# A graph and feed-forward network on one core: one-column clearing, degrees from a row of ones, a folded adapter, and token tiles stationary in four products

## The chip, the cores and the metric

One core of a Trainium2 chip runs the program. The metric is the device time in microseconds (us) of one launch, as the median over runs. A profiled execution has its own time, which stands beside its span. Engines: PE (TensorE), DVE (VectorE), ACT (ScalarE), POOL (GpSimd), SP (which issues most of the loads).

## What is computed

`x` has 1250 tokens of 768 features; 20000 edges `src -> dst` carry weights. Each of four blocks adds to `x` a function of `layernorm(x)`. The change touches the first two:

```
# block 1: adapter and two graph layers
h = relu(x @ Wd + bd) @ Wu + bu + x                 # Wd 768 x 24, Wu 24 x 768
h = relu(gcn(h, W1, b1)); h = gcn(h, W2, b2)        # hidden size 256
# gcn: x = x @ W; deg = segment_sum(ew, col) + 1; dinv = rsqrt(deg)
#      out = segment_sum(dinv[row] * ew * dinv[col] * x[row], col) + dinv^2 * x + b

# block 2: router bits, attention, feed-forward, low-rank adapters
q, k, v = xa @ wq.T + bq, xa @ wk.T + bk, xa @ wv.T + bv      # 12 heads of 64
o = softmax(q k / 8) v @ wo.T + bo
h = x + bits[:, 0] * o
out = h + bits[:, 1] * (gelu(ln(h) @ fc1.T + b1) @ fc2.T + b2)
out = out + sum over 3 of sel_k * (out @ lra_down_k.T) @ lra_up_k.T
```

Block 3 is a graph attention network, block 4 a mixture of eight experts; the change leaves them alone.

## The kernel before

Tokens stand in ten tiles of 125. A feature-major array `[128, k, 1250]` (F0, F1) holds 128 features on the partitions; a token-major one (`xt`, `t0`) holds 125 tokens. All products are f32 save the one-hot ones (bf16) and a few in attention.

**The adjacency loop** (PE from L668, DVE from L1396, ACT from L1102) fills the dense weight matrix `r10` and the counts. The 1250 destinations are cut into 50 buckets of 25. For a bucket, PE clears the three banks of a set by products with a row of zeros over 512 columns (L674), then runs turns: in a turn DVE builds two one-hot pairs (L1405: sources, L1407: destinations times 1 and three parts of the weight), each in its own buffer, and PE multiplies them (L679). DVE waits for PE to be done with a buffer (`pair_used`), PE for DVE (`pair_hot`). A product of one column closes the set (L684). ACT moves the counts out of the set (`n_taken`); DVE sums the three weight parts into `r10` in `take_weights` (L1386), one bucket late, and PE waits for both before it clears that set again. `hot_src` has 125 x 10 columns and 4 spare ones, which are zero.

Beside this, by a written order: after bucket 6, 11, ... 46 and after the last one, `turn_counts(t)` (L615 to L630) transposes the counts of a tile in three groups of 4, 4 and 2 blocks and sums its degrees by ten products with a column of ones (L626, 20 rows in the trace); DVE takes the layer norm's statistics of `x` in buckets 5 to 14 (L1416), ACT the root after bucket 15, and from bucket 17 on, every third bucket, `turn_row` (L632 to L640) transposes a normalised tile into `f0`. The two banks `up` go round between these turns.

**The adapter** (L697 to L704): a job is a product with one stationary weight tile and three chunks of 417, 417 and 416 columns (`job`, L527 to L543). One job gives the 24 rows of `Wd`, ACT applies ReLU, six jobs give the 768 rows of `Wu`, and DVE adds bias and residual into `f1` (L1445). The first layer's products (L720) then take token tiles of `f1` as stationary and `W1` as moving operand, 256 columns.

**Jobs that go back to rows**: the values, the attention output, the second feed-forward product and the low-rank up product use `jobs_back` (L596): jobs in pairs with the weights stationary, an evacuation into `ys`, then 60 transposes in groups through `up` (`back`, L548), and DVE adds or copies them into token-major rows (L1516, L1318). L1612 is the evacuation of the masked ones, L1641 the last residual. `masked_back` multiplies by the router's masks before the transposes, feature-major. Weights are streamed by SP into two slots `wsl`, one load a job; a load waits for the job that used its slot (`load`, L415 to L424). `tile_bank` (L708) is the other form, which the graph layers use: a ring of six banks, a token tile stationary, 384 columns moving (L739), `tile_done` and `tile_used` between PE and DVE. After the attention output and after the second feed-forward product, `rows_to_features` (L570 to L584) turns rows back.

Of the kernel before, what the change touches and what calls it, by code (L numbers as in the profile page):

```python
# [26 lines left out]
P = 128  # L27
# [29 lines left out]
GH = 256  # L57
RING = 6
# [18 lines left out]

def counts_turned_after(n):

    return n // 5 - 1 if n % 5 == 1 and n > 5 else None  # L80


def row_turned_after(n):

    return (n - 17) // 3 if n >= 17 and (n - 17) % 3 == 0 and n <= 44 else None


def turns_after(n):

    return sum(3 * (counts_turned_after(i) is not None) + 2 * (row_turned_after(i) is not None) for i in range(n))  # L90
# [37 lines left out]
def repeat(eng, n, per):  # L128
# [10 lines left out]
    for t, by in per:  # L139
# [5 lines left out]
        "adapter": (7, 0), "pair": (2, 0), "pairs3": (6, 0), "pairs3_back": (6, 18),  # L145
# [81 lines left out]
def build(nc, A, out):  # L227
    ctx = ExitStack()
    with ctx:
        def sb(name, shape, dt=F32):  # L230
# [6 lines left out]
                 "row_normal", "diagonal_in", "deg_done", "deg_ready", "deg_root", "root_inverted", "gcn_w_in", "gcn_w2_in",  # L237
                 "tile_done", "tile_used", "g_summed", "g_rows",
# [23 lines left out]
        r10 = R[0:TL, :].rearrange("p (t n) -> p t n", t=TT)  # L262
        rk = R[:, 0:KD * N].rearrange("p (k n) -> p k n", k=KD)
# [41 lines left out]
        ones = piece(16)  # L305

# [21 lines left out]
        assert at_ + 16 <= TT * N  # L328

# [60 lines left out]
        w_side = [s[0:TL, :, PER:4 * PER].rearrange("p k (q d) -> p k d q", q=3) for s in sets]  # L390
# [19 lines left out]
        def _(sp):  # L410
# [37 lines left out]
            for dst, name in ((wd[:, :, :], "wd"), (w3[:, :, :], "w3"), (wm2[:, :, :], "wm2"), (dif, "dif")):  # L448
                sp.dma_start(dst, A[name]).then_inc(S["small_in"], 16)
            for m in range(2):  # L450
# [3 lines left out]
            sp.wait_ge(S["side_done"], turns_after(45))  # L454
# [3 lines left out]
            E.skip("adapter")  # L458
            sp.wait_ge(S["tile_done"], TT)
            E.skip("pair")  # L460
            if BLOCKS > 1:
# [8 lines left out]
                stream("fc2")  # L470
                E.skip("rows")
                stream("lra_down")
                stream("lra_up")
# [50 lines left out]
        def _(pe):  # L524
# [71 lines left out]
            def jobs_back(kts, f):  # L596

                with E.loop(3, jobs=2, weights=2, units=6):
                    for s in [job(slot_w, kts, on(f)) for _ in range(2)]:
                        E.JO[s].wait(pe)  # L600
                        back(s)
                E.wait_all_out()
# [15 lines left out]
            def turn_counts(t):  # L618

                pe.wait_ge(S["n_taken"], 5 * (t + 1))  # L620
                for g, n in GROUPS:
                    bank = side_bank()
                    if g == GROUPS[2][0]:
                        pe.wait_ge(S["w_taken"], 5 * (t + 1))
                        for k in range(TT):
                            nc.tensor.matmul(bank[0:TL, 2 * P:2 * P + 1], r10[:, k, tok(t)], ones[0:TL, 0:1], start=(k == 0),  # L626
                                             stop=(k == TT - 1))
                    for j in range(n):
                        tr = nc.tensor.transpose(bank[0:TL, j * P:j * P + TL], sides[:, t % 2, g + j, :], ident[0:TL, 0:TL])
                    tr.then_inc(S["side_done"], 1)  # L630
# [37 lines left out]
            for b in range(BUCKETS):  # L668
# [4 lines left out]
                for c in range(3):  # L673
                    nc.tensor.matmul(jp[b % 2][:, c, :], zrow[:, 0:P], zrow, start=True, stop=False, skip_group_check=True)  # L674
# [13 lines left out]
                if counts_turned_after(b) is not None:  # L688
                    turn_counts(counts_turned_after(b))
                if row_turned_after(b) is not None:  # L690
                    turn_row(row_turned_after(b))
            turn_counts(TT - 1)
            pe.wait_ge(S["side_used"], side[0])
            pe.wait_ge(S["n_taken"], BUCKETS)
            pe.wait_ge(S["w_taken"], BUCKETS)

            pe.wait_ge(S["small_in"], 64)  # L697
            job(lambda s, k: wd[:, k, :], KD, on(f0), m=BOT, weights=False)
            E.wait_all_out()
# [4 lines left out]
            E.wait_all_out()  # L704
# [12 lines left out]
            for t in range(TT):  # L717
                bank = tile_bank()
                for k in range(KD):
                    mm = nc.tensor.matmul(bank[0:TL, 0:GH], f1[:, k, tok(t)], w1_part[k // 4][:, k % 4, :], start=(k == 0),  # L720
                                          stop=(k == KD - 1))
                mm.then_inc(S["tile_done"], 1)
# [20 lines left out]
            if BLOCKS > 1:  # L743
# [24 lines left out]

                pe.wait_ge(S["affine_act"], 2)
# [4 lines left out]
                jobs_back(KD, f0)  # L774
# [73 lines left out]
                E.wait_all_out()  # L848
# [31 lines left out]
                jobs_back(KD, f0)  # L880
# [4 lines left out]
                jobs_back(3, f1)  # L885
                rows_to_features()
                jobs(6, KD, f0)
                jobs_back(KD, f1)
# [113 lines left out]
        def _(act):  # L1002
# [65 lines left out]
            def staged_pairs(name):  # L1068
                with E.loop(3, jobs=2, units=6) as i:
                    for h in range(2):  # L1070
                        staged(ACT.Identity if name else ACT.Copy, name, i * 2 + h)
                    E.skip_in_loop(units=6)

# [15 lines left out]
            def counts_out(t):  # L1089
# [12 lines left out]
            for b in range(BUCKETS):  # L1102
# [5 lines left out]
                if b == 15:  # L1108
                    root(1)
# [892 lines left out]
```

## Time and profile before

| | us |
|---|---|
| runs, median of 3 | 3143.13 (3142.03 to 3149.08) |
| profiled execution, its own time | 3153.85 |
| its span | 3152.2 |
| PE busy | 2822.7 |
| DVE busy | 1087.6 |
| ACT busy | 542.4 |
| POOL busy | 383.2 |

The span runs from the first instruction to the last in one profiled execution; the 1.65 us between it and the execution's time lie around it. Busy times are sums over the span, so they say nothing of which engine the others wait for in a stage.

### The profile page before, as it was taken

How to read it: one execution, taken by the hardware profiler on the slowest of the kernel's cores; microseconds unless marked ns; L12 is line 12 of the kernel's file. 1: busy time of each engine (PE TensorE's matmuls, PEld its weight loads, DVE VectorE, ACT ScalarE, POOL GpSimd, SP SyncE). 2: the span in 40 equal slices, each digit the busy share in tenths (PEclk: the TensorE clock that was granted, in tenths of full speed). 3: DMA queues.
4: the chain of work that ended last, by engine and by line, in shares of the span. 5: the costliest groups of instructions: out<-in, count | busy, mean ns of one | idle time of the engine just before them, and what ended most of it. 6: DMA issues, size and time to landing. Idle time of an engine off the chain costs nothing.

```text
span 3152.2 us, 36868 instructions
## 1 busy us (share of the span) xinstructions
PE 2822.7 (90%) x13650; PEld 1740.0 (55%) x13651; DVE 1087.6 (35%) x2229; ACT 542.4 (17%) x924; POOL 383.2 (12%) x291
## 2 busy tenths in 40 slices
PE   7899999999999999998889999999998599999970
PEld 5667585555554444444455565555555477777750
DVE  6666413200036665543331238107322301000006
ACT  0111110311112333330110114003102111111111
POOL 0000000000004666671000000000000000000012
PEclk8576799999999999999899979999999799999995
DMA  2000201110100000002001220000003331122234
GB/s 70 1 1 1 51 11 25 47 35 30 30 25 1 1 1 1 1 1 69 15 25 37 78 45 25 5 0 15 15 0 128 142 155 65 35 111 114 115 116 141
DMA packets 30173, 140.69 MB, mean 45 GB/s; under 512 B 7748, under 2 KB 12351, under 8 KB 27215
## 3 DMA queue, kind: packets, MB, share of 16 engines
q1 hardware_dynamic: 18592, 88.61, 7.8%
q0 software_dynamic: 11488, 50.84, 5.6%
q8 instruction: 59, 0.97, 0.1%
q14 instruction: 34, 0.28, 0.0%
HBM read 115.32 MB, written 25.66 MB: 45 GB/s over the span
## 4 chain that ended last, share of the span: by engine, by line
PE 80%; DVE 10%; issue 5%; ACT 2%; DVEq 1%; POOL 1%; DMA 1%; ACTq 0%; POOLq 0%; SPq 0%
PE job_banks L536 36%; PE job_banks L982 8%; PE job_banks L993 8%; PE job_banks L793 4%; PE job_banks L827 4%; PE unit_bank L844 4%; PE job_banks L679 3%; PE unit_bank L548 1%; PE job_banks L674 1%; PE job_banks L728 1%; PE job_banks L579 1%; DVE R L1525 1%; PE unit_bank L626 1%; PE job_banks L831 1%; PE unit_bank L898 1%
## 5 line engine op out<-in xcount | busy, mean ns | idle before, releaser
L536 PE MATMUL job_banks<-F,weights 128*128 128x416 f32 (+1 forms) x2244 | 806.0, 520 | 20.6 <-DVE F L1486 5.0
L536 PEld LDWEIGHTS job_banks<-F,weights 128*128 128x128 f32 x2244 | 428.1, 192 | 386.7 <-issue 383.8
L536 PE MATMUL job_banks<-R,hstage 125*128 125x417 f32 (+1 forms) x720 | 253.4, 513 | 3.9 <-DVE hstage L1656 3.9
L1525 DVE TENSOR_REDUCE R<-job_banks 125x1 f32<-125x417 f32 x360 | 194.1, 586 | 147.0 <-PE job_banks L793 146.2
L679 PE MATMUL job_banks<-hstage 125*128 125x100 bf16 x2160 | 180.2, 263 | 27.0 <-DVE hstage L1407 25.0
L536 PEld LDWEIGHTS job_banks<-R,hstage 125*128 125x128 f32 x720 | 135.5, 189 | 119.0 <-issue 119.0
L679 PEld LDWEIGHTS job_banks<-hstage 125*128 125x128 bf16 x2160 | 154.2, 130 | 78.7 <-DVE hstage L1407 66.7
L793 PE MATMUL job_banks<-R,F 64*125 64x417 f32 x720 | 167.7, 542 | 23.5 <-DVE R L1558 11.1
L982 PE MATMUL job_banks<-kstage,R 128*128 128x128 f32 x1344 | 158.7, 281 | 8.8 <-issue 7.7
L982 PEld LDWEIGHTS job_banks<-kstage,R 128*128 128x128 f32 x1344 | 157.9, 198 | 13.7 <-issue 9.5
L827 PE MATMUL job_banks<-F,R 64*125 64x417 f32 x720 | 157.6, 514 | 1.3 <-DVE R L1525 1.3
L1405 DVE TENSOR_SCALAR hstage<-iota,F 125x1250 bf16<-125x1250 f16 x216 | 118.3, 547 | 116.4 <-PE job_banks L679 96.3
L993 PE MATMUL job_banks<-R,weights 128*128 128x384 f32 x448 | 148.2, 489 | 10.5 <-ACT weights L1019 10.5
L1019 ACT ACTIVATE F<-job_banks 125x250 f32<-125x250 f32 (+3 forms) x142 | 79.3, 569 | 432.5 <-PE job_banks L684 251.1
L993 PEld LDWEIGHTS job_banks<-R,weights 128*128 128x128 f32 x448 | 84.0, 190 | 69.4 <-ACT weights L1019 13.7
L793 PEld LDWEIGHTS job_banks<-R,F 64*125 64x125 f32 x720 | 66.8, 185 | 93.3 <-DVE R L1525 41.5
L982 PE MATMUL job_banks<-kstage,F 128*128 128x128 f32 x960 | 110.8, 278 | 7.7 <-issue 7.7
L982 PEld LDWEIGHTS job_banks<-kstage,F 128*128 128x128 f32 x960 | 110.1, 194 | 11.7 <-issue 10.1
L1819 DVE COPY kstage<-job_banks 128x512 f32<-128x512 f32 x25 | 17.3, 691 | 284.3 <-PE job_banks L964 284.3
L993 PE MATMUL job_banks<-F,weights 128*128 128x384 f32 x320 | 105.9, 489 | 7.5 <-ACT weights L1019 7.5
L1160 ACT ACTIVATE ystage<-job_banks 125x834 f32<-125x834 f32 x90 | 78.0, 867 | 189.4 <-PE job_banks L831 189.0
L1836 DVE COPY ystage<-job_banks 128x384 f32<-128x384 f32 x48 | 26.8, 557 | 234.1 <-PE job_banks L993 234.1
(323 smaller groups left out, 3014.8 us busy)
## 6 DMA issues: line engine op xcount, KB each, us to landing
R<-in_down SPq DMA_DIRECT2D x4, 3072.0 KB, 11.1
R<-in_up SPq DMA_DIRECT2D x4, 3072.0 KB, 18.4
F<-in_down SPq DMA_DIRECT2D x4, 3072.0 KB, 11.2
F<-in_up SPq DMA_DIRECT2D x4, 3072.0 KB, 17.9
y_dram<-ystage POOLq DMA_DIRECT2D x24, 384.0 KB, 2.6
weights<-in_wqkv SPq DMA_DIRECT2D x18, 384.0 KB, 3.1
R<-in_gat_wt POOLq DMA_DIRECT2D x1, 4608.0 KB, 14.8
weights<-in_gat_w SPq DMA_DIRECT2D x12, 384.0 KB, 3.0
```

What stands on the lines that cost most here:

```text
L536: mm = nc.tensor.matmul(jp[s][0:m, c, 0:n], lhs(s, k), rhs(k, at, n), start=(k == 0), stop=(k == kts - 1))
L548: tr = nc.tensor.transpose(o(up[b]), x, ident[0:k, 0:k])
L679: mm = nc.tensor.matmul(sets[b % 2][:, k, 0:4 * PER], hot_src[s][:, k * TL:k * TL + P], hot_dst[s].rearrange("p q d -> p (q d)"), start=Fa ...
L793: nc.tensor.matmul(banks[0:TL, turn_bank(u, ahead) + h, 0:CW], f1[mine, hp, tok(t)], rk[mine, hp, EVEN[c]:EVEN[c] + CW], start=True, stop= ...
L827: nc.tensor.matmul(banks[0:TL, 2 * (n % 2) + h, 0:CW], rk[mine, hp, tok(kt)], f1[mine, hp, qs_], start=True, stop=False)
L844: mm = nc.tensor.matmul(up[q % 2][h * HD:(h + 1) * HD, 0:CW], xt[:, kt, hp * P + h * HD:hp * P + (h + 1) * HD], p_tile[n % HELD][:, h, :], ...
L982: mm = nc.tensor.matmul(jp[0][:, j // 4, j % 4 * P:(j % 4 + 1) * P], w_down[h][:, bass.ts(j * KD + k, P)], x_feat[:, bass.ts(k, P)], start ...
L993: mm = nc.tensor.matmul(jp[1][:, c, 0:D // 2], z_feat[:, bass.ts(k, P)], w_up[h][:, bass.ds(k * D + c * (D // 2), D // 2)], start=(k == 0) ...
L1019: return nc.scalar.activation(o, i, func, **kw)
L1160: nc.scalar.activation(p_tile[n % HELD], banks[0:TL, 2 * (n % 2):2 * (n % 2) + 2, 0:CW], ACT.Exp, scale=HD ** -0.5).then_inc(S["exp_done"], 1)
L1405: V.tensor_scalar(hot_src[s][:, 0:N], iota[0:TL, :], srcf[:, bass.ds(e, 1)], None, ALU.is_equal)
L1525: V.tensor_reduce(peaks[:, t, h, c:c + 1], banks[0:TL, bank + h, 0:CW], AX.X, ALU.max).then_inc(S["turn_used"], 1)
```

## The change

Parts in the first block: the clear is one column instead of 512. One of the spare columns of `hot_src` is 1, so the one-hot product also fills a row 125 of the set with the sums, `take_weights` takes 126 partitions, and a tile's degrees are one product with row 125 (stationary 126 partitions, one column). The 1 that is added to the degrees moves into ACT's root as its bias. The three groups of `turn_counts` follow after three different buckets; rows are turned after other buckets, and the statistics are taken earlier. `Wu` is turned and multiplied by `W1` in the loop (`fold_up_weights`, `folded`, 25 rows with the bias), so the first layer takes `f0` and, per tile, one more product with 25 rows, and the up product is gone. The down product writes three strips of 24 rows at partitions 0, 32 and 64.

In the second block: `half_rows` takes the place of `jobs_back` for all four outputs, with biases as rows (`bias_row`, `bias_out`) and masks as columns per token (`keep`). Its weights come as columns, 36 transfers issued by SP.

```diff
+ROWS_AFTER = (10, 14, 15, 20, 24, 25, 30, 35, 40, 45)
+FOLD_AFTER = (7, 8)
 def counts_turned_after(n):
-    return n // 5 - 1 if n % 5 == 1 and n > 5 else None
+    return divmod(n - 6, 5) if n > 5 and n % 5 in (1, 2, 3) else None
...
@@ sync
+            sp.dma_start(wu_rows, A["wu"]).then_inc(S["wu_in"], 16)
...
-                stream("wqkv")
-                stream("wo")
+                stream("wqkv", 0, 2)
+                for slot, n in enumerate(masked):
+                    sp.wait_ge(S[f"job_done{slot}"], n)
+                for m in range(2 * KD, 3 * KD):
+                    for part in range(2):
+                        columns(outer[part], "wqkv", m, part, 2)
+                stream("wqkv", 2, 10)
+                sp.wait_ge(S["key_done"], 4 * STEPS)
+                for m in range(KD):
+                    columns(wo_rows, "wo", m, 0)
...
@@ tensor
+            def half_rows(kts, f, weights, name, loads):
+                for t in range(TT):
+                    for c in range(2):
+                        bank = tile_bank()
+                        if t == 0 and c == 0:
+                            pe.wait_ge(S[f"{name}_in"], 16 * loads)
+                        for k in range(kts):
+                            mm = nc.tensor.matmul(bank[0:TL, 0:D // 2], f[:, k, tok(t)], weights(k, c * (D // 2)), start=(k == 0),
+                                                  stop=(k == kts - 1))
+                        mm.then_inc(S["tile_done"], 1)
+                pe.wait_ge(S["tile_used"], tiles[0])
...
+            def fold_up_weights():
+                pe.wait_ge(S["gcn_w_in"], 64)
+                pe.wait_ge(S["side_used"], side[0])
+                pe.wait_ge(S["up_bias_in"], 1)
+                bank = side_bank()
+                for k in range(KD):
+                    for c in range(3):
+                        mm = nc.tensor.matmul(bank[32 * c:32 * c + BOT + 1, 0:GH], wu_feat[:, k, :], w1_part[k // 4][:, k % 4, :],
+                                              start=(k == 0), stop=(k == KD - 1))
...
-                    nc.tensor.matmul(jp[b % 2][:, c, :], zrow[:, 0:P], zrow, start=True, stop=False, skip_group_check=True)
+                    nc.tensor.matmul(jp[b % 2][:, c, 0:1], zrow[:, 0:P], zrow[:, 0:1], start=True, stop=False, skip_group_check=True)
...
-            job(lambda s, k: wd[:, k, :], KD, on(f0), m=BOT, weights=False)
-            E.wait_all_out()
-            pe.wait_ge(S["wu_in"], 16)
-            for m in range(KD):
-                job(lambda s, k: hs[1][0:BOT, bass.ts(m, P)], 1, lambda k, at, n: hs[0][0:BOT, bass.ds(at, n)],
-                    weights=False)
+            for k in range(KD):
+                for c, (g, n) in enumerate(SPREAD):
+                    mm = nc.tensor.matmul(up[0][32 * c:32 * c + BOT, 0:n * TL], wd[:, k, :], f0[:, k, g * TL:(g + n) * TL],
+                                          start=(k == 0), stop=(k == KD - 1))
...
-                jobs_back(KD, f0)
+                half_rows(KD, f0, outer_w, "wqkv", 2 * KD)
...
@@ vector
+                def masked_half(k):
+                    return lambda t, c, bank, at: V.scalar_tensor_tensor(t0[:, t, at], bank, keep[:, k, t:t + 1], t0[:, t, at],
+                                                                         ALU.mult, ALU.add)
+                finish, last = tile_stats(t0)
+                take_halves(masked_half(0), finish)
```

## Rows read from the trace of the kernel before

**Rows 1.** The page's chain of waits, shares of the span by engine.

```profile
PE 80%; DVE 10%; issue 5%; ACT 2%; DVEq 1%; POOL 1%; DMA 1%; ACTq 0%; POOLq 0%; SPq 0%
```

**Rows 2.** Groups by line: instruction, count, busy us, mean ns, idle before.

```profile
L679 PE MATMUL job_banks<-hstage 125*128 125x100 bf16 x2160 | 180.2, 263 | 27.0 <-DVE hstage L1407 25.0
...
L674 PE MATMUL job_banks<-kstage 1*128 1x512 bf16 x150 | 60.7, 529 | 4.9 <-issue 2.9 <-DVE R L1386 1.8
...
L626 PE MATMUL unit_bank<-small,R 125*125 125x1 f32 x200 | 32.4, 293 | 1.5 <-ACT TC L1019 1.5
```

**Rows 3.** Timeline, loop buckets at half rate: start, length, engine, line, idle before.

```profile
21.45 1.46 PE L674 MATMUL job_banks<-kstage 1*128 1x512 bf16 x3 [2.85 <-issue]
...
26.82 1.44 PE L674 MATMUL job_banks<-kstage 1*128 1x512 bf16 x3
...
208.35 0.31 DVE L1407 SCALAR_TENSOR_TENSOR hstage<-iota,F 125x100 bf16<-125x100 f16 x1
...
209.11 1.85 PE L679 MATMUL job_banks<-hstage 125*128 125x100 bf16 x20
...
211.21 1.85 PE L679 MATMUL job_banks<-hstage 125*128 125x100 bf16 x20 [0.26 <-DVE hstage L1407]
```

**Rows 4.** Timeline, the clears around a bucket at full rate.

```profile
240.22 0.81 PE L674 MATMUL job_banks<-kstage 1*128 1x512 bf16 x3
...
244.46 0.80 PE L674 MATMUL job_banks<-kstage 1*128 1x512 bf16 x3 [0.33 <-DVE R L1386]
```

**Rows 5.** Timeline, counts and degrees of a tile between two buckets.

```profile
91.85 2.04 PE L629 MATMUL unit_bank<-ident,F 125*125 125x125 f32 x8
...
93.73 4.36 PE L626 MATMUL unit_bank<-small,R 125*125 125x1 f32 x20
...
101.30 0.55 DVE L1405 TENSOR_SCALAR hstage<-iota,F 125x1250 bf16<-125x1250 f16 x1 [7.53 <-PE job_banks L679]
```

**Rows 6.** Windows of the loop: busy (count) of PE, PEld, DVE, ACT, POOL; clock; DMA.

```profile
37.00:352.00 315.00, 285.32 (x2661) 213.71 (x2659) 208.14 (x509) 42.26 (x105) 0.00 (x0) 0.65 0.01 4
...
95.00:100.00 5.00, 5.00 (x20) 3.69 (x20) 0.00 (x0) 0.44 (x2) 0.00 (x0) 0.50 0.00 0
...
205.00:230.00 25.00, 22.05 (x247) 16.10 (x245) 20.29 (x48) 2.78 (x7) 0.00 (x0) 0.73 0.00 1
```

**Rows 7.** PE's timeline: the adapter's two products and the first layer's.

```profile
358.31 14.57 PE L536 MATMUL job_banks<-F,wd 128*24 128x417 f32 x36 [0.53 <-ACT small L1019]
373.57 23.39 PE L536 MATMUL job_banks<-hstage 24*128 24x417 f32 x36 [0.69 <-ACT hstage L1019]
397.70 28.73 PE L720 MATMUL job_banks<-weights,F 128*125 128x256 f32 x120 [0.74 <-DVE F L1445]
```

**Rows 8.** Chain in order of time: products of two heads in attention.

```profile
971.02 1.55 PE unit_bank L844 x8
```

**Rows 9.** Chain in order of time: 417-column job rows, 384-column token-tile rows.

```profile
870.83 25.45 PE job_banks L536 x72
...
514.47 26.08 PE job_banks L739 x80
```

**Rows 10.** Windows of the four outputs, each to the next stage's first product.

```profile
841.60:930.80 89.20, 84.85 (x276) 47.98 (x275) 10.56 (x20) 12.85 (x20) 0.00 (x0) 1.00 0.10 31
1434.20:1532.40 98.20, 86.67 (x276) 48.92 (x276) 34.38 (x81) 0.21 (x1) 0.00 (x0) 0.95 0.22 52
1589.60:1642.40 52.80, 47.45 (x169) 27.86 (x169) 22.41 (x38) 0.00 (x0) 0.00 (x0) 1.00 0.12 34
1731.00:1820.60 89.60, 85.22 (x276) 48.27 (x277) 22.72 (x41) 10.62 (x19) 0.53 (x1) 1.00 0.23 83
```

**Rows 11.** Timeline: the statistics after the attention output.

```profile
1525.30 3.36 DVE L1269 BATCH_NORM_STATS2 small<-TC  x10 [0.26 <-DVE TC L1318]
```

**Rows 12.** Loads of narrow pieces: issues, KB each, median us to landing.

```profile
ystage<-in_w SPq DMA_DIRECT2D x6, 128.0 KB, 2.7
weights<-in_w SPq DMA_DIRECT2D x2, 256.0 KB, 16.7
```

More of the change, by code:

```diff
@@ L57 @@
 GH = 256
+SPREAD = [(0, 4), (4, 3), (7, 3)]
 RING = 6
@@ L594, in jobs, with outer_w, bias_row @@
                 E.wait_all_out()
[L596 to L601, printed above, removed]
-                E.wait_all_out()
+            def half_rows(kts, f, weights, name, loads):
[9 more added lines that the diff above has]
+                pe.wait_ge(S["tile_used"], tiles[0])
+            def outer_w(k, at):
+                return outer[k // 3][:, k % 3, at:at + D // 2]
+            def bias_row(name):
+                for k in range(KD):
+                    mm = nc.tensor.matmul(up[k // 4][0:TL, k % 4 * P:(k % 4 + 1) * P], col(name, k).to_broadcast([P, TL]),
+                                          ident[:, :], start=True, stop=True)
+                return mm
             def agg():
@@ L773, in _ @@
                         job(slot_w, KD, on(f0))
-                jobs_back(KD, f0)
+                pe.wait_ge(S["bias_rows"], 2)
+                bias_row("bo")
+                pe.wait_ge(S["masks_set"], 1)
+                for k in range(2):
+                    for t in range(TT):
+                        mm = nc.tensor.matmul(up[1][0:TL, 2 * P + k * TT + t:2 * P + k * TT + t + 1], masks[0:1, k, tok(t)], one_b,
+                                              start=True, stop=True)
+                mm.then_inc(S["bias_turned"], 1)
+                E.wait_all_out()
+                half_rows(KD, f0, outer_w, "wqkv", 2 * KD)
                 def turn_bank(u, ahead):
@@ L1442, in _ @@
             dve.wait_ge(S["root_inverted"], 1)
-            E.skip_in_loop(jobs=1)
-            for m in range(KD):
-                take(lambda s, bank, at, n: V.scalar_tensor_tensor(f1[:, m, bass.ds(at, n)], bank, col("bu", m),
-                                                                   f0[:, m, bass.ds(at, n)], ALU.add, ALU.add))
             for t in range(TT):
@@ L1606, in _ @@
                     invert(k, 3 * HP - 1)
-                def masked_back(name, mask, with_stats):
-                    with E.loop(3, jobs=2, units=6, extra=[(chain, int(with_stats))]) as i:
-                        for h in range(2):
-                            take(lambda s, bank, at, n: V.scalar_tensor_tensor(
-                                ys[s][:, bass.ds(at, n)], bank, col(name, i * 2 + h), masks[:, mask, bass.ds(at, n)],
-                                ALU.add, ALU.mult))
-                        add_pair(t0, i)
-                        if with_stats:
-                            settled_stats(t0, i)
-                masked_back("bo", 0, True)
+                def masked_half(k):
[3 more added lines that the diff above has]
+                take_halves(masked_half(0), finish)
+                then(last[0])
                 stats_of(t0, 4, have=True)
@@ L1633, in _ @@
                                                                     masks[:, bass.ds(i + 2, 1), bass.ds(at, n)], ALU.mult))
-                dve.wait_ge(S["x_back"], 16)
-                with E.loop(3, jobs=2, units=6, extra=[(chain, 2)]) as i:
-                    E.skip_in_loop(jobs=2)
-                    add_pair(t0, i)
-                    for t in E.TO:
-                        t.wait(dve, alone=True)
-                    x = xt[:, :, bass.ds(i * (2 * P), 2 * P)]
-                    then(V.tensor_tensor(x, x, t0[:, :, bass.ds(i * (2 * P), 2 * P)], ALU.add))
-                    then(chunk_stats(xt, i))
+                finish, last = tile_stats(xt)
+                take_halves(lambda t, c, bank, at: V.tensor_tensor(xt[:, t, at], xt[:, t, at], bank, ALU.add), finish)
+                then(last[0])
                 V.memset(zs[:, 0:1], 0.0).then_inc(S["x_done"], 1)
@@ L1868, in _ @@
                 pool.dma_start(x_dram, X[0:TL, :]).then_inc(S["x_saved"], 16)
[L1869 removed]
+                E.skip("rows", "r_in", "r_o1", "r_o2", "logits", "masks", "qk")
                 for n in range(HP * STEPS):
```

249 lines of the change are left out of this document (164 added, 85 removed).

## The prediction

> **What bounds the kernel now.** I read the chain of waits first [rows 1]: 80% of it is TensorE (PE), 10% VectorE (DVE). So time goes where PE work goes away, or where PE stands on its path. The groups by line come next [rows 2]; in the adjacency loop three kinds stand out: the one-hot products (L679), the clears of 512 columns (L674, 150 in 50 buckets) and the degree sums (L626). The timeline then shows what each bucket waits for [rows 3 to 5], and the windows the granted clock [rows 6]. For the adapter and the four outputs I read PE's own timeline and windows [rows 7 to 11]. An f32 product of the source is two MATMUL rows in the trace.
>
> **The loop: clears.** At half rate (1.2 GHz) a bucket with two turns lasts 5.37 us (21.45 to 26.82) [rows 3], and its clear 1.44. Yet the clear is mostly cover for DVE: in the bucket near 208 the first one-hots are ready at 208.35 + 0.31 = 208.66, and the products start at 209.11. DVE is late next, so a clear of one column gives 0.45 less some 0.1 of handover: 0.35, not 1.4. At full rate (2.4 GHz) the bucket lasts 4.24 (240.22 to 244.46), and PE has already stood 0.33 for DVE's L1386 before its clear [rows 4]: the gain is about nothing. There are 108 turns (2160 products over 20) in 50 buckets [rows 2], in the timeline two or three a bucket: 42 buckets of two and 8 of three. Another turn costs 1.85 + 0.26 = 2.1 at half rate [rows 3], and 1.7 at full rate in the ratio of the buckets. The plain loop is thus 42 x 5.0 + 8 x 7.1 = 267 at half rate, 42 x 4.24 + 8 x 5.9 = 225 at full rate.
>
> **The loop: what stands beside it.** Today each tile's eight transposes and its degree sums stand together between two buckets: 2.04 and 4.36 us, then two more transposes, and DVE idles 7.53 us [rows 5]. That is on the path, nine times in the loop. Now the sum is one product of two rows (some 0.4), and the transposes come in three portions of at most 4 x 0.255 = 1.0. At half rate PE has, after the shortened clear, about 0.55 to spare before DVE's next one-hots, so each of 27 portions costs some 0.45: 12 us. The ten row turns of six transposes (1.5) cost 0.9 each: 9. The statistics, six an iteration in five iterations in place of three in ten, lose their cover: 6 x 0.34 [rows 11] less what is spare is 1.6, x 5 = 8. The fold at bucket 8 (36 rows of 256 columns) waits for ScalarE's square root and its own evacuations and costs 3 to 15, taken as 10 with the turn of the up weights. Together 39 at half rate; at full rate, where the portions shrink and DVE hides them, 24. The extra setting of constants lies under the first loads.
>
> So the loop is 306 at half rate and 249 at full rate. Which rate? Over the loop the clock is 0.65, three tenths of it at full rate; in the degree sums it is 0.50 though PE is busy 5.00 of 5.00; in a stretch without them 0.73, nearly half [rows 6]. With the sums gone I take 45%: 280, and 4 for the last tile's three portions. Before it was 336.9 (21.45 to 358.31) [rows 3, 7]. **Gain 53.**
>
> **The adapter.** It falls from 358.31 to the end of the first layer's products, 397.70 + 28.73 = 426.4: 68.1 us [rows 7]. Removed: 36 rows of the second product, 23.4, and its evacuations. The down product stays, spread over three strips of 24 rows; the trace has no three strips. Serial it costs 14.6 as now; nearest, and the same kind, are the head pairs of L844, which put two strips of 64 side by side: 8 rows in 1.55, against 8 x 25.45/72 = 2.83 one by one [rows 8, 9], a factor of 1.82. I take 12.7/1.82 = 7.0; wholly side by side it would be 12 x 0.42 = 5.0. Ends 5 and 15. Added: 20 rows in the first layer at 28.73/120 = 0.24, so 33.5. The ReLU evacuations lie under the first tile's 12 rows. After: 40.7. **Gain 27** (19 to 29). The Trainium skill, "TensorE: Matmul & The Clock Gate", Part 3, gives 2.38 times for three column strips; by that the down product would be an estimated 5.3 and the gain 1.7 more, and no row here shows three strips.
>
> **The four outputs.** Now: weights stationary, 417 columns, 25.45/72 = 0.3535 us a row, then 60 transposes through two banks that stand for DVE. Then: token tiles stationary, 384 columns. That form exists: the second graph layer's L739, 80 rows in 26.08, 0.326 a row [rows 9]. DVE's new work is 20 half tiles (0.53 each by its 20 instructions in 10.56) and ten full-width ones of about double that, beside 78 us of PE.
> - Values: 89.2 now [rows 10]. Then: a bias row of 12 products, each under the 0.24 of a 256-column row [rows 7], and 20 one-column products, 3.5 with the last keys' evacuation beside them; 240 x 0.326 = 78.2; DVE's last half, its bias and its constants, 1.2. That is 82.9; a bias row (2) earlier on PE's path remains. Gain 4.3.
> - Attention output: 98.2 now; then 78.2, an estimated 1.5 for a slow start (clock 0.95 there), and a tail of 5.8: half tile 0.9, three statistics 1.1, and the 3.75 from the last statistic to the first turned row (1525.30 + 3.36 to 1532.4) [rows 10, 11]. Ten statistics shrink to three. Gain 12.7. The third bias row lies in that tail.
> - Second feed-forward product: 52.8 now; 120 x 0.326 = 39.1 and a tail of 2.2. Gain 11.5. The bias that DVE adds beforehand lies under the first product's 38 us.
> - Low-rank up: 89.6 now; 78.2 and 1.0. Gain 10.4. The statistics after it stay under L898, as now.
>
> **Gain 39.** Bounds: at 0.3535 a row all 840 rows would cost 23 more; if the handovers vanished, 5 less. Queues: SP issues 36 narrow transfers in place of 24 job loads. For the values and the up product, 12 of 192 KB stand ahead of the third job load, which PE needs two jobs (25 us) later. The loads of 128 KB in the same narrow pieces land in 2.7 each [rows 12]. 12 of them end to end, at 1.5 times the size, would be 48.6, so 24 late at each of two places, 47 in all; in flight side by side they are in time. I take nothing, since six were issued together and the median of 2.7 held, and keep 47 as an end; later still is rival 4. The attention output's and the second feed-forward weights load during attention, long before use. POOL loses its load of the up weights, which SP now issues early, and its copies to and from memory wait for the same events as before.
>
> **Sum.** 53 + 27 + 39 = 119 off the profiled 3153.85, so 3034.9. That execution is 10.7 over the median of the three runs, 3143.13; the same gain from there is **3024**.
>
> **Rivals.**
> 1. PE stays at half rate through the loop (chance 0.2). For it: 0.65 on average today, and less work on PE. Against: the sums hold it low, and without them it reaches 0.73. Loop 306: gain 93, 3050. Here the Trainium skill speaks against the change: "TensorE: Matmul & The Clock Gate", Part 1, has the clock throttled unless activity frees it, and clears and sums are activity. By that rule this rival is what comes; the trace disagrees in part, with 0.50 while the sums keep PE busy.
> 2. Full rate almost throughout (0.2). For it: 0.73 without sums. Loop 249: gain 150, 2993.
> 3. The clears matter more than DVE's rows allow, or the fold and the new portions cost their upper ends, both within 25 us of the forecast (0.1): 2999 or 3049.
> 4. **Slower**: the narrow loads come late (0.03). Place: SP's queue ahead of the third query weight and the third low-rank weight. Price: the 256 KB loads of the first layer land after 16.7 [rows 12]; 12 one after another are 200, less 25 of cover, twice: 350 lost, 3374. It decides from 7 us a transfer ((119/2 + 25)/12). Against: those 16.7 were spent behind the load of x.
> 5. The change does nothing (0.02): the degree row and the folded weights would have to bring a wait as long as the one removed, for instance ScalarE ahead of each portion: 3140.
>
> The forecast has 0.45. Rivals 1 to 3 lie 26 to 31 away; their bounds (adapter 8, outputs 23) widen that. The range **2980 to 3072** leaves out rivals 4 and 5 and the far ends, some 0.2. A measurement tells 0.2% (6 us) from no change: faster 0.95, same 0.02, slower 0.03.
>
> **What would show it.** Right: clears of 0.2; no idle of 7 us on DVE in the loop; adapter gone and some 7 us of down product; rows of 384 columns at 0.326 in stages of about 83, 86, 41 and 79; loop end near 305. Wrong: a loop end above 330; PE idle behind a weight load after the masks or after the second row turn; strips one after another (14 us); a row of the outputs above 0.35.

## The result, and the profile after

The changed kernel takes 3014.93 us (median of 4, 3011.45 to 3016.29) against 3146.11 before (4 runs beside it): ratio 0.9577, 95% interval 0.9553 to 0.9602, so 131 us faster. The forecast was 3024, range 2980 to 3072. The profiled execution of the changed kernel took 3016.29 us, its span is 3014.6, against 3152.2 before: 137.6 less, since the profiled execution of before lay 7.7 above its median and this one 1.4. The ratios below leave out one execution of 6087.44 us of the kernel with repeated tall clears; the record shows no cause for it.

First the chain of waits of the changed kernel, shares of the span by engine:

```profile
PE 74%; DVE 12%; issue 7%; DVEq 3%; ACT 2%; POOL 1%; DMA 1%; ACTq 0%; POOLq 0%; SPq 0%
```

TensorE still sets the end, with 6 points less than in [rows 1]; VectorE has gained 2. Part of "issue" is no wait at all: one piece of 12.67 us at 510.13 lies on a stretch in which weight loads go on every 0.35 us and products are missing from the records.

The groups by line, answering to [rows 2]: count, busy us, mean ns, idle before.

```profile
L758 PE MATMUL job_banks<-hstage 125*128 125x100 bf16 x2160 | 151.6, 231 | 62.2 <-DVE hstage L1515 56.9
...
L753 PE MATMUL job_banks<-kstage 1*128 1x1 bf16 x150 | 11.0, 162 | 4.8 <-issue 2.9 <-DVE R L1494 1.8
...
L685 PE MATMUL unit_bank<-ident,R 126*125 126x1 f32 x20 | 4.2, 277 | 0.0
```

The clears fell from 60.7 to 11.0 us and the degrees from 32.4 to 4.2. But the same 2160 one-hot products went from 180.2 to 151.6 us as well: their shapes are the same, and in the rows below 20 of them take 1.85 us at half rate and 1.30 at full rate, so it is the clock. And TensorE now stands 62.2 us ahead of them in place of 27.0, for VectorE's one-hots.

TensorE's timeline of two buckets, at half rate and at full rate, answering to [rows 3 and 4] (start, length, idle before):

```profile
25.13 0.21 PE L753 MATMUL job_banks<-kstage 1*128 1x1 bf16 x3
26.04 1.85 PE L758 MATMUL job_banks<-hstage 125*128 125x100 bf16 x20 [0.70 <-DVE hstage L1515]
28.14 1.85 PE L758 MATMUL job_banks<-hstage 125*128 125x100 bf16 x20 [0.26 <-DVE hstage L1515]
...
30.02 0.21 PE L753 MATMUL job_banks<-kstage 1*128 1x1 bf16 x3
...
99.89 0.22 PE L753 MATMUL job_banks<-kstage 1*128 1x1 bf16 x3
100.58 1.31 PE L758 MATMUL job_banks<-hstage 125*128 125x100 bf16 x20 [0.47 <-DVE hstage L1515]
102.29 1.30 PE L758 MATMUL job_banks<-hstage 125*128 125x100 bf16 x20 [0.40 <-DVE hstage L1515]
...
104.31 0.22 PE L753 MATMUL job_banks<-kstage 1*128 1x1 bf16 x3
```

The half-rate bucket lasts 4.89 in place of 5.37, and the product now waits 0.70 for VectorE behind the short clear. The full-rate bucket with a portion of transposes in it lasts 4.42, against 4.24 without one before. Windows of the changed kernel: the loop, the down product, the four outputs (length, then busy and count of PE, PEld, DVE, ACT, POOL, the granted clock, DMA):

```profile
21.30:290.78 269.48, 203.04 (x2682) 163.49 (x2683) 216.93 (x532) 46.77 (x118) 0.00 (x0) 0.84 0.04 13
291.00:298.00 7.00, 7.00 (x36) 2.08 (x30) 6.97 (x11) 0.06 (x1) 0.73 (x1) 0.71 0.54 114
748.55:829.51 80.96, 80.31 (x274) 47.48 (x272) 20.34 (x30) 2.84 (x5) 0.00 (x0) 1.00 0.00 1
1333.17:1418.59 85.42, 80.72 (x253) 47.16 (x253) 25.62 (x65) 2.37 (x4) 0.00 (x0) 0.98 0.25 57
1475.06:1515.74 40.68, 38.93 (x120) 22.42 (x121) 13.04 (x22) 0.00 (x0) 0.00 (x0) 1.00 0.03 10
1603.28:1681.56 78.28, 77.63 (x240) 44.94 (x241) 20.82 (x48) 0.00 (x0) 0.56 (x1) 1.00 0.17 66
...
37.00:290.70 253.70, 190.38 (x2531) 152.24 (x2528) 206.25 (x506) 45.57 (x114) 0.00 (x0) 0.86 0.02 5
```

The loop with its last tile ends at 290.78 instead of 358.31: 269.5 us for 336.9, at a clock of 0.86 from 37 us on, where [rows 6] had 0.65. TensorE was busy 285.32 of 315.00 us there and is busy 190.38 of 253.70 now: it works a smaller part of the time at a higher clock. The adapter's place is shown by TensorE's timeline:

```profile
290.78 7.35 PE L781 MATMUL unit_bank<-F,wd 128*24 128x500 f32 x36 [0.53 <-ACT small L1115]
298.06 2.21 PE L800 MATMUL job_banks<-weights,F 128*125 128x256 f32 x9
```

The 36 rows of [rows 7] went from 14.57 to 7.35. The loads in narrow pieces, from the page's DMA issues (issues, KB each, median us to landing):

```profile
ystage<-in_wqkv SPq DMA_DIRECT2D x6, 192.0 KB, 3.7
hstage<-in_wqkv SPq DMA_DIRECT2D x6, 192.0 KB, 3.9
hstage<-in_fc SPq DMA_DIRECT2D x6, 192.0 KB, 21.4
ystage<-in_lra_up SPq DMA_DIRECT2D x6, 192.0 KB, 3.6
```

Only the second feed-forward weights land late, and those are needed long afterwards.

### The profile page after: what moved, and what is told of

It reads as the page before. It is cut to its first block, busy times and chain, and to the rows that moved or that the text cites. A ratio compares the mean times of both kernels' runs of the same rounds, so it can differ in the third digit from the quotient of the medians.

```text
span 3014.6 us, 35708 instructions
## 1 busy us (share of the span) xinstructions
PE 2671.1 (89%) x13396; PEld 1653.9 (55%) x13397; DVE 1079.1 (36%) x2213; ACT 526.6 (17%) x900; POOL 383.6 (13%) x290
## 4 chain that ended last, share of the span: by engine, by line
PE 74%; DVE 12%; issue 7%; DVEq 3%; ACT 2%; POOL 1%; DMA 1%; ACTq 0%; POOLq 0%; SPq 0%
PE job_banks L581 25%; PE job_banks L649 9%; PE job_banks L1078 9%; PE job_banks L1089 8%; PE job_banks L888 4%; PE job_banks L922 4%; PE unit_bank L939 4%; PE job_banks L813 1%; DVE R L1659 1%; DVE hstage L1515 1%; PE job_banks L624 1%; PE job_banks L758 1%; PE job_banks L926 1%; DVE hstage L1811 1%; DVE hstage L1809 1%
## 5 line engine op out<-in xcount | busy, mean ns | idle before, releaser
L581 PE MATMUL job_banks<-F,weights 128*128 128x417 f32 (+1 forms) x1488 | 535.1, 521 | 13.5 <-DVE F L1590 5.0
L581 PEld LDWEIGHTS job_banks<-F,weights 128*128 128x128 f32 x1488 | 284.9, 193 | 254.7 <-issue 254.6
L758 PE MATMUL job_banks<-hstage 125*128 125x100 bf16 x2160 | 151.6, 231 | 62.2 <-DVE hstage L1515 56.9
L758 PEld LDWEIGHTS job_banks<-hstage 125*128 125x128 bf16 x2160 | 122.7, 111 | 87.1 <-DVE hstage L1515 86.7
L649 PE MATMUL job_banks<-hstage,F 128*125 128x384 f32 x360 | 122.9, 486 | 0.7 <-issue 0.7
L1078 PEld LDWEIGHTS job_banks<-kstage,F 128*128 128x128 f32 x960 | 111.7, 197 | 11.8 <-issue 10.2
```

Source lines behind the costliest of these rows:

```text
L581: mm = nc.tensor.matmul(jp[s][0:m, c, 0:n], lhs(s, k), rhs(k, at, n), start=(k == 0), stop=(k == kts - 1))
L649: mm = nc.tensor.matmul(bank[0:TL, 0:D // 2], f[:, k, tok(t)], weights(k, c * (D // 2)), start=(k == 0), stop=(k == kts - 1))
L758: mm = nc.tensor.matmul(sets[b % 2][:, k, 0:4 * PER], hot_src[s][:, k * TL:k * TL + P], hot_dst[s].rearrange("p q d -> p (q d)"), start=Fa ...
L1078: mm = nc.tensor.matmul(jp[0][:, j // 4, j % 4 * P:(j % 4 + 1) * P], w_down[h][:, bass.ts(j * KD + k, P)], x_feat[:, bass.ts(k, P)], start ...
```

## The experiments

Eleven kernels. For all but the repeated down product, the table has what the windows and the first and last rows of the loop show: its length, the granted clock from 37 us to its end, and the ratio to the kernel before.

| kernel | loop us | clock | ratio, 95% interval |
|---|---|---|---|
| before | 336.9 | 0.65 | 1 |
| changed | 269.5 | 0.86 | 0.9577, 0.9553 to 0.9602 |
| changed, clears of 512 columns | 303.4 | 0.69 | 0.9649, 0.9629 to 0.9669 |
| changed, degrees from products of ones | 289.5 | 0.80 | 0.9647, 0.9631 to 0.9663 |
| changed, a tile's turning together | 278.4 | 0.76 | 0.9608, 0.9592 to 0.9624 |
| before, narrow clears alone | 309.0 | 0.69 | 0.9933, 0.9910 to 0.9957 |
| before, tall clears | 295.7 | 0.91 | 0.9865, 0.9843 to 0.9888 |
| changed, tall clears | 262.4 | 0.94 | 0.9540, 0.9519 to 0.9562 |
| changed, tall clears of 256 columns | 260.7 | 0.94 | 0.9538, 0.9522 to 0.9554 |
| changed, tall clears repeated | 256.7 | 1.00 | 0.9531, 0.9512 to 0.9550 |
| before, the four outputs alone | 317.8 | 0.71 | 0.9847, 0.9818 to 0.9875 |
| changed, rows staged by GpSimd | 269.1 | 0.85 | 0.9559, 0.9535 to 0.9584 |

The line of the four outputs alone is a warning: its loop is that of the kernel before, instruction for instruction, and still 19 us shorter than in the profile of before. A loop with wide one-row clears wanders between the two rates, so single loops of that kind are compared to some 20 us only. Part of this lies between executions of one kernel: the four of the outputs alone go from 3087.94 to 3106.63 us, and the profiled one is the shortest. The mean clock of the whole program, which every execution has, separates the kernels better: 0.916 to 0.925 before and 0.945 to 0.949 with tall clears there; 0.931 to 0.938 in the changed kernel with wide clears, 0.945 to 0.947 as changed, 0.956 to 0.958 with tall clears.

**Wide clears back.**

```diff
-    nc.tensor.matmul(jp[b % 2][:, c, 0:1], zrow[:, 0:P], zrow[:, 0:1], start=True, ...
+    nc.tensor.matmul(jp[b % 2][:, c, :], zrow[:, 0:P], zrow, start=True, ...
```

> The kernel after, with its three clears a bucket 512 columns wide again; the rest as it is. Measure: the loop, 21.31 to 290.78 = 269.5 us in the changed kernel, its granted clock, and the time against before. Theory A (the clears weigh little by themselves, the loop's gain comes with the clock, and the clock does not hang on them): at full rate PE stands 0.47 us for VectorE behind a clear of 0.22, so a clear of 0.80 costs 0.1 to 0.2 in some 40 buckets and about 0.5 in the few at half rate that have no other cover: loop 275 to 281, clock over most of it still at full rate, 5 to 12 us slower than the change. Theory B (the clears hold the clock low): the buckets go back to 5.4 us at half rate, loop 300 to 312, clock near 0.6, 30 to 42 us slower. Theory C (wide clears raise the clock in the first 55 us, where the changed kernel has 0.60 and the kernel before had 0.7 to 0.8 from 37 us on): the first ten buckets get shorter, loop at or below 270.

The loop took 303.4, 34 more than in the changed kernel and inside theory B's range, though by the two ratios the whole program lost only 23 us, less than theory B's 30. Its timeline in a full-rate stretch, and two windows:

```profile
131.85 0.82 PE L753 MATMUL job_banks<-kstage 1*128 1x512 bf16 x3
132.60 1.19 PE L758 MATMUL job_banks<-hstage 125*128 125x100 bf16 x20
...
136.33 0.82 PE L753 MATMUL job_banks<-kstage 1*128 1x512 bf16 x3
```

```profile
21.30:200.00 178.70, 152.47 (x1672) 110.23 (x1671) 138.49 (x347) 28.49 (x71) 0.00 (x0) 0.77 0.04 15
200.00:324.38 124.38, 115.71 (x1013) 85.04 (x1011) 79.28 (x186) 18.46 (x48) 0.00 (x0) 0.56 0.03 7
```

As long as the clock is full, a bucket with the wide clear and a portion of transposes lasts 4.48, 0.06 more than with the short one: the length alone costs even less than theory A's 0.1 to 0.2. What costs the 34 us is that the clock falls, to 0.56 in the loop's second part.

**Degrees from products of ones back.**

```diff
-    nc.tensor.matmul(bank[0:TL, 2 * P:2 * P + 1], R[0:TL + 1, ...], ident[0:TL + 1, TL:TL + 1], start=True, stop=True)
+    for k in range(TT):
+        nc.tensor.matmul(bank[0:TL, 2 * P:2 * P + 1], r10[:, k, tok(t)], ones[0:TL, 0:1], start=(k == 0), ...
```

> The kernel after, with each tile's degree taken again from ten one-column products with a column of ones (20 rows) in the third portion, in place of the one product with the summed row. Theory A (the sums cost their own time and no more): 20 rows are 4.36 us at half rate and by the ratio of the two rates about 2.2 at full rate, the product that they replace is 0.38, and VectorE's lateness of 0.47 hides part: 1.8 to 4.0 each, in nine buckets and the last tile 18 to 40 us; the other buckets keep their 4.3 to 4.5 us and full rate. Theory B (the sums drop the clock, and the buckets after them run at half rate): besides that, some two of the five buckets a tile take 4.9 to 5.4: 10 to 20 us more, 40 to 60 in all, and the clock of the loop's second half falls from 0.9 to 0.7 or less.

```profile
37.00:310.70 273.70, 219.84 (x2709) 184.69 (x2706) 206.69 (x506) 45.58 (x114) 0.00 (x0) 0.80 0.02 5
```

Loop 289.5, 20 more: inside theory A's 18 to 40. The clock fell a little, 0.86 to 0.80, not to the 0.7 of theory B. The sums cost mostly their own time.

**A tile's turning together.**

```diff
-    return divmod(n - 6, 5) if n > 5 and n % 5 in (1, 2, 3) else None
+    return n // 5 - 1 if n % 5 == 1 and n > 5 else None
```

> The kernel after, with the three portions of a tile's turning (8 transposes and the degree) put together behind one bucket again, the degree still one product. Theory A (spreading hides the transposes behind VectorE and no more): one stretch of about 1.9 us at full rate less 0.45 of VectorE's lateness is 1.4, today's three portions lengthen a bucket from 4.24 to 4.42 each, 0.54: some 0.9 more, nine times, 6 to 12 us slower, clock as in the change. Theory B (the portions between the buckets are what holds the clock up): buckets without a portion fall back to half rate, 4.9 in place of 4.4 in some 25 buckets: 18 to 30 us slower, clock of the loop's later stretches 0.7 or less. Theory C (placement does nothing): within 3 us.

```profile
37.00:299.20 262.20, 200.22 (x2521) 165.03 (x2521) 206.37 (x505) 45.00 (x114) 0.00 (x0) 0.76 0.02 5
```

Loop 278.4, 9 more, theory A's size. But the clock is 0.76, so part of the 9 may be theory B's; how much stays open.

**The down product, repeated.** The kernel writes the down product seven times over, which adds work and leaves the result alone.

```diff
-    for k in range(KD):
+    for again in range(4):
+        for k in range(KD):
+            for c, (g, n) in enumerate(SPREAD): ...
+    for again in range(3):
         for c, (g, n) in enumerate(SPREAD):
+            for k in range(KD): ...
```

> The kernel after, with the down product of the adapter written four times in the order of the change (strip by strip within each of the six slices) and then three times strip after strip (all six slices of one strip before the next); the result is the last one's. Per 36 rows: the change shows 7.35 us, at a clock of 0.71. Theory A (three strips run side by side and the 7.35 had half rate in it): the second to fourth copy take 4.5 to 6.0 each, near 12.7 / 2.4. Theory B (the factor of the two-strip row, 1.82, holds at full rate): 7.0 each. Theory C (nothing runs side by side): 12.7 each. For the order strip after strip: 12 to 13 each if neighbours must stand next to each other in the queue, the same as the first order if not.

TensorE's timeline of this kernel, the four copies in the change's order, then the three strip after strip:

```profile
289.40 22.41 PE L782 MATMUL unit_bank<-F,wd 128*24 128x500 f32 x144 [0.53 <-ACT small L1121]
311.66 26.81 PE L787 MATMUL unit_bank<-F,wd 128*24 128x500 f32 x108
```

This kernel ran once. 22.41 / 4 is 5.6, the start at half rate among it; if the first copy took 7.35 as in the changed kernel, the other three took 5.0 each, an estimate in theory A's range. In the tall-clear kernel below, at full rate, the 36 rows take 5.21. Strip after strip they take 26.81 / 3 = 8.94 at a clock of 1.00, which neither number of the expectation had (12 to 13, or the same).

**The four outputs alone.** The kernel before with the change's second block.

```diff
-                jobs_back(KD, f0)
+                half_rows(KD, f0, outer_w, "wqkv", 2 * KD)
...
-                jobs_back(KD, f1)
+                half_rows(KD, f1, outer_w, "lra_up", 2 * KD)
```

> The kernel before, with the second block of the change alone (token tiles stationary for the values, the attention output, the second feed-forward product and the low-rank up product, their narrow loads and their bias rows); loop and adapter as before. In the changed kernel the four stages are shorter by some 6 (values, the bias row taken off), 12.8 (98.2 to 85.4), 12.1 (52.8 to 40.7) and 11.3 (89.6 to 78.3): 42. Theory A (the outputs' gain stands by itself and none is given back): 40 to 44 us faster than before, ratio 0.986 to 0.9875. Theory B (part of it is lost again behind the last of them, where the changed kernel's lead falls from 140 to 134 us): 34 to 38 faster, ratio 0.988 to 0.989, with the same stages shorter and later stages longer.

The medians differ by 49.6 us; the profiled execution, 11.8 below its median, also has a short loop, so the outputs are read from what follows it. The row sums behind the low-rank product, in the kernel before and in this one:

```profile
1820.62 28.82 PE unit_bank L898 x144
1756.41 28.03 PE unit_bank L956 x144
```

From the loop's end to there it takes 1756.41 - 339.21 = 1417.2 us, before it was 1820.62 - 358.31 = 1462.3: 45 gained, and the lead is kept to the end (1329.9 us of span follow, 1331.6 before). Theory A, a little above its 44; theory B is out.

**Narrow clears alone.** The first diff the other way round, on the kernel before.

> The kernel before, with the three clears of a bucket one column wide and nothing else changed. Its loop was 21.45 to 358.31, 336.9 us, at a clock of 0.65. Theory A (the prediction's working: VectorE is late behind the clear, so it is worth 0.35 a bucket at half rate and nothing at full rate, and the clock stays): loop 322 to 330, 7 to 15 us faster. Theory B (the wide clears hold the clock low also here): 300 to 312, clock 0.8 or more outside the degree sums, 25 to 37 us faster. Theory C (with the degree sums still there, the clock falls at each tile and stays low, clears or not; and a shorter clear lowers it further): loop above 330.

```profile
37.00:330.47 293.47, 238.96 (x2676) 208.06 (x2675) 207.74 (x507) 44.02 (x109) 0.72 (x1) 0.69 0.02 5
```

Loop 309.0, in theory B's range, but at a clock of 0.69, not 0.8, and only 9 below the 317.8 of the same loop in the kernel with the four outputs alone. By total time the gain is 21 us (0.0067 of 3149), between the two theories. A half-rate bucket is 5.37 - 4.89 = 0.48 shorter; a clock of 0.65 is half rate for 70%, some 35 of the 50 buckets, so the length alone gives an estimated 17 of the 21. Theory A then has most of the cause, with too small a size; that the clock gained anything here is not shown.

**Tall clears.** The run that tells length and rows apart: the clear is 512 columns wide again and takes TensorE as long as the wide one, but it is a product of 128 rows of zeros.

```diff
+        zfull = kst[:, 600:856].bitcast(BF16)
...
-    nc.tensor.matmul(jp[b % 2][:, c, 0:1], zrow[:, 0:P], zrow[:, 0:1], start=True, ...
+    nc.tensor.matmul(jp[b % 2][:, c, :], zfull[:, 0:P], zfull, start=True, ...
...
```

> The kernel after, with clears of 512 columns again, but as products of 128 rows of zeros in place of one row: as long on TensorE as the wide clears of the earlier run, whose loop took 303 us and ended at half rate. Theory A (what pulls the clock down is that a one-row product counts for little while it fills TensorE): with 128 rows the clock stays at full rate, loop 275 to 283, 26 us faster than the wide one-row clears. Theory B (it is the clear's length, whatever its rows): the loop takes 298 to 308 and the clock falls to half rate in its second half again. Theory C (full rows hold the clock up even where the changed kernel is at half rate, from 21 to 75 us): loop at or below 270.

TensorE's timeline, and a window of this kernel:

```profile
30.68 0.81 PE L754 MATMUL job_banks<-kstage 128*128 128x512 bf16 x3 [0.31 <-DVE R L1495]
31.62 1.30 PE L759 MATMUL job_banks<-hstage 125*128 125x100 bf16 x20
...
35.10 0.81 PE L754 MATMUL job_banks<-kstage 128*128 128x512 bf16 x3 [0.32 <-DVE R L1495]
...
283.41 5.21 PE L782 MATMUL unit_bank<-F,wd 128*24 128x500 f32 x36 [0.53 <-ACT small L1116]
```

```profile
140.00:283.40 143.40, 119.79 (x1581) 85.53 (x1577) 122.69 (x292) 28.79 (x73) 0.00 (x0) 1.00 0.02 7
```

Loop 262.4, where the same length in one row took 303.4. From 140 us on the clock is 1.00 throughout, and the second to fourth buckets already run at full rate, where the changed kernel's run almost wholly at half rate; in the fifth, behind a wait of 1.60 for VectorE, the products fall to half rate. Theory B is out; the time is below theory A's and meets theory C's.

**The same on the kernel before.**

> The kernel before, with its three 512-column clears a bucket made of 128 rows of zeros in place of one; nothing else is changed, and every clear takes TensorE as long as it did at the same clock. Loop before: 336.9 us at a clock of 0.65. Theory A (the one-row clear pulls the clock down, the tall one does not): the clock between the degree sums goes to 0.85 or more, the loop to 290 to 315, 22 to 45 us faster than before. Theory B (with the degree sums in the loop the clock falls at each tile in any case, and the tall clears gained in the changed kernel only because the sums were gone): loop 325 to 345, within 12 us of before.

A window of this kernel's loop:

```profile
37.00:317.10 280.10, 227.42 (x2671) 168.88 (x2669) 206.04 (x507) 43.27 (x109) 0.72 (x1) 0.91 0.02 5
```

Loop 295.7, 41 less than before, clock 0.91 for 0.65, with the degree sums still in it: theory A. In total 0.9865, 42 us, more than the narrow clears gain there.

**Tall clears repeated.**

```diff
+FILL = {4: 3, 5: 2, 6: 3, 8: 4, 10: 3}
...
-                for c in range(3):
+                for c in list(range(3)) * FILL.get(b, 1):
```

> The kernel after with tall clears, and these repeated (3, 2, 3, 4 and 3 times in place of once) in buckets 4, 5, 6, 8 and 10, where TensorE stands 0.8 to 2.7 us for VectorE's statistics and the clock falls to half rate after it. Loop with tall clears: 21.0 to 283.4, clock 0.79 from 21 to 75 us. Theory A (the clock falls because TensorE idles there, and keeping it busy with 128 rows holds it): clock above 0.9 to 75 us, loop 3 to 7 us shorter. Theory B (VectorE sets the pace there at either clock): clock higher, loop within 2 us. Theory C (at half rate the repeated clears last 1.4 each and stand on the path): loop 3 to 10 us longer.

```profile
37.00:277.80 240.80, 197.73 (x2561) 138.32 (x2557) 205.36 (x506) 45.44 (x114) 0.00 (x0) 1.00 0.02 6
21.00:75.00 54.00, 40.89 (x482) 26.65 (x485) 43.98 (x122) 6.74 (x17) 0.00 (x0) 0.97 0.14 47
```

These windows show a clock of 0.97 in the first 54 us, where tall clears alone have 0.78, and 1.00 behind 37 us; the loop is 5.7 shorter again: theory A. At 0.9531 this is the lowest ratio of the study, with an interval just below that of the changed kernel; it is not told apart from the other two kernels with tall clears, 0.9540 and 0.9538.

**Tall clears of 256 columns.** Shown against the kernel with tall clears.

```diff
-    nc.tensor.matmul(jp[b % 2][:, c, :], zfull[:, 0:P], zfull, start=True, ...
+    nc.tensor.matmul(jp[b % 2][:, c, 0:256], zfull[:, 0:P], zfull[:, 0:256], start=True, ...
```

> The kernel after with tall clears of 256 columns in place of 512, 0.41 us in place of 0.81 at full rate. Theory A (the clears' rows matter, and half the columns are enough to hold the clock, the rest is hidden behind VectorE): loop 258 to 264 in place of 262.4 with 512 columns, clock 0.95 or more from 140 us on. Theory B (what holds the clock is how much of the time full rows run): the clock falls in stretches to 0.8 to 0.9 as in the changed kernel with one-column clears, loop 264 to 270.

Loop 260.7, and from 140 to 260 us the clock is 1.00: theory A, though the 1.7 us to the full width are less than loops differ by.

**Rows staged by GpSimd.**

```diff
-                if row_turned_after(b + 1) is not None:
-                    row_staged(row_turned_after(b + 1))
...
+            for t in range(TT):
+                nc.gpsimd.tensor_scalar(Y[0:TL, ...], xt[:, t, :], mvt[:, t, 0:1], rs[0:TL, t:t + 1], ...
```

> The kernel after, with the ten rows of normalized tokens staged by GpSimd, which is idle in the loop, in place of VectorE (0.67 us each). Theory A (at full rate VectorE sets the loop's pace, the ten stagings stand on it): loop 262 to 266 in place of 269.5, some 4 to 7 us faster than the change. Theory B (the row turns wait for GpSimd, whose instructions of this size take 1.7 to 2.0 us elsewhere, or VectorE's own instructions get slower beside it): loop 270 to 280. Theory C (VectorE idles between its instructions anyway): within 2 us of the change.

VectorE's source one-hots over the span, in the changed kernel and in this one:

```profile
L1513 DVE TENSOR_SCALAR hstage<-iota,F 125x1250 bf16<-125x1250 f16 x216 | 118.1, 547 | 52.6 <-PE job_banks L758 30.4
L1507 DVE TENSOR_SCALAR hstage<-iota,F 125x1250 bf16<-125x1250 f16 x216 | 122.9, 569 | 51.4 <-PE job_banks L758 26.7
```

Loop 269.1, the time of theory C, but its cause is not shown. GpSimd was busy 31.93 us for ten rows, 3.2 each. That took 6.7 us of work from VectorE, yet VectorE is as busy in the loop as in the changed kernel, 217.5 us against 216.9: the same 216 one-hots took 4.8 more. Those that ran while GpSimd was at work took up to 1.20 us each; none in the changed kernel took more than 0.55. That is the second half of theory B, without its loss of time. What VectorE's stagings are worth by themselves stays open.

## Why the prediction held, and where it did not

**Sign and size.** The three parts gained 67, 27 and 45 in the profile where 53, 27 and 39 were forecast. The sum of 119 was 12 short of the 131 between the medians, and 19 short of the 137.6 between the two profiles, from which its terms were read.

**The loop: the step that failed is the rate.** The prediction bounded the loop with 306 at half and 249 at full rate, and took full rate for 45% of it. The clock was 0.84, which is full rate for (0.84 - 0.5) / 0.5 = 68%. With that share its own working gives 306 - 0.68 x 57 + 4 = 271, and 269.5 was measured: bounds and costs held in sum, the share did not, and the loop's end came at 290.78, not near 305. The measured loop lies between the forecast's 284 and rival 2, full rate almost throughout, with 249 and 4 for the last tile; only the kernel with repeated tall clears comes near that rival, 256.7 at 1.00.

**Why the rate.** The prediction laid the low clock to the degree sums, and costed the clears only by what VectorE hides. That was right for their length (0.06 a bucket at full rate, 0.48 in place of 0.35 at half rate) and missed that the one-row clear itself pulls the clock down. With the sums gone and the wide clears kept, the clock is 0.69, which is full rate for 38% by the same working, not far from the 45% taken; with the clears narrow as well it is 0.86. The sums weigh less than was taken: put back, they lower it to 0.80. Shown: one row or 128 rows, at the same length, is a clock of 0.69 or 0.94 in the changed kernel and 0.65 or 0.91 in the one before. The Trainium skill, "TensorE: Matmul & The Clock Gate", Part 1, says that "the default state is throttled, and activity releases the throttle". Rival 1 read that as busy time and had the clock stay down; the trace disagrees with that reading, since TensorE's busy share fell (285.32 of 315.00 us to 190.38 of 253.70) and its clock rose. Busy time alone does not tell the clock here: clears of 0.82 and 0.81 us go with 0.69 and 0.94.

**The smaller terms.** Undoing one part at a time costs 34 (clears), 20 (sums) and 9 (spreading) of the loop, or 23, 22 and 10 by the ratios of the whole program; that the first three come to 63 of the loop's 67 is no proof that they add, as each moves the clock. The statistics were taken at 8, 1.6 in each of five buckets; the buckets beginning at 39.85, 46.06 and 52.06 stand 2.2 for VectorE, 1.5 more than the 0.70 of a bucket without them. The fold, taken as 10 with the turn of the up weights, has its 36 rows in 5.33 us and a wait of 1.24.

**The adapter: right by two misses.** The down product took 7.35 where 7.0 was forecast from two strips' factor of 1.82. At full rate it takes 5.21, a factor of 12.7 / 5.21 = 2.4: three strips do run side by side, and almost wholly, near the 5.0 that the prediction gave as the lower end. Half rate in part of it (0.71) happened to make up for that. The Trainium skill, "TensorE: Matmul & The Clock Gate", Part 3, has 2.38 for three column strips; the trace agrees with it at full rate, and the two-strip row was the poorer guide. The first layer took 34.1 (ten tiles of 3.41) for 33.5.

**The outputs.** Stages of 81.0, 85.4, 40.7 and 78.3 were measured for 82.9, 85.5, 41.3 and 79.2. A row takes 77.61 / 240 = 0.3234, not 0.326; over 840 rows that is 2 us. The values' bias row stands 2.9 us earlier on the path, for 2. By windows it is 41.5; the lead grows by 45, from 94.2 at 332 us to 139.1 at 1681.56, and the 3 between lie in the pieces beside the stages; 1.5 of the lead is gone again at the end of the span.

**Rival 4**, late narrow loads, did not come: the values' 192 KB land in 3.7 and 3.9 us, where 7 was the point from which it decides. Whether it would with other loads in flight wasn't tried, though 21.4 for the feed-forward weights shows that such a load can be that slow.

## What to carry to other kernels

Before an instruction is costed at nothing because another engine hides it, look at the granted clock of its stretch: here the length of the clears was mostly hidden, and what one row in place of 128 did to the clock was worth 34 to 42 us of the whole program. Where a stage of TensorE runs below full rate, ask which products fill it, and try the same instruction with all rows in use, which is one line; in the changed kernel, less work in one row and more work in 128 rows both helped. Compare such stages by the clock and by several kernels and executions, since the same loop differed by 19 us between two profiles.

## What the runs showed of the hardware

- A clear of the same 512 columns, in zeros both times, left the clock at 0.69 with one row and at 0.94 with 128 rows (0.65 and 0.91 on the kernel before). Adding such products where TensorE would wait brought it to 1.00 and shortened the loop by 5.7 us.
- Three strips of 24 output rows issued by turns took 5.21 us for 36 rows; strip after strip 8.94. One strip of all tokens is an estimated 12.7, which its 14.57 us at a clock of 0.87 bear out. So some overlap was left with strip after strip as well; how it comes about was not settled.
- GpSimd took 3.2 us for a 125x768 subtract-and-multiply that takes VectorE 0.67, and VectorE's one-hots of 0.55 us took up to 1.20 beside it.
